# A one-core embedding, attention and mixture-of-experts kernel: the attention residual by tiles of 128 tokens inside the attention loop, with routing steps between its turns

## The chip, the cores and the metric

The kernel runs on one core of a Trainium2 chip. The metric is device time in microseconds (us) for one execution. TensorE (PE) does the matmuls, VectorE (DVE) and ScalarE (ACT) the elementwise work and reductions, GpSimd (POOL) elementwise work and the indirect transfers, SyncE (SP) only issues transfers.

## What is computed

4096 tokens (2 x 2048), width 256, one layer:

```python
h = (U * s @ Vt)[x]                          # factored embedding, 25000 x 64 times 64 x 256
q = relu(layernorm(h) @ Wq.T + bq)           # 16 heads of 16; k and v come from given keys and values (1024)
attn = softmax(q_h @ k_h.T / 4)              # over 1024 keys, for each head
a = attn @ v_h
a = transpose(a, (0, 1, 3, 2)).reshape(B, S, 256)   # (head, channel, position) read as rows of 256
h = h + (a + layernorm(h))
xt = layernorm(h)
probs = softmax(xt @ wg)                     # 8 experts
idx = argmax(probs); locations = cumsum(one_hot(idx)) - one_hot(idx)   # capacity 512 per expert
exp_out = (dispatched xt) @ W_e.T + b_e
h = h + gate * exp_out                       # for the tokens that were kept
```

Because of the transposed reshape, a row of `a` (one token of the residual) holds 256 positions of one channel of one head. One attention block therefore yields whole rows for 128 tokens.

## The kernel before

**Order.** All engines run one program each, written out by hand and tied by semaphores. After a front (embedding, projections of keys, queries and values, some 95 us) come 32 attention blocks, block `i` being one batch, one group of 4 heads and 512 positions. A block has 8 steps `t` of 128 keys. In a step TensorE writes four tiles of plain scores for the row maxima (`maximum`, L764) and two slots of shifted scores (`score`, L776), and multiplies the exponentials of the step before by the values (`pv`, L786). The maxima run 11 steps ahead (`AHEAD`), so the last 11 steps have none. VectorE reduces each maximum tile (`unit`, L1243), with three PSUM banks between the two engines; at the first and third unit of a block it negates and transposes the maxima (L1250, L1256), with two small GpSimd steps between (`split_max`), and SP loads them into the query tile (`load_m`, L302) before the next block starts. ScalarE takes the exponentials (`exps`, L1040) and keeps the accumulated output once per block (`keep_acc`, L1048).

**Slots.** The scores and all other work that borrows the same PSUM banks go through one ordered list:

```python
SEQ += [("S", i, t, 0), ("S", i, t, 1)]
...
if n >= 2:
    pe.wait_ge(sm["slot_done"], n - 1)
```

Slot `n` uses one of two bank pairs, so it waits until ScalarE has emptied slot `n - 2`. Blocks 4 to 7 already carry four inserted embedding groups (`turn_tokens` L671, `embed` L681, kept by ScalarE at L966), blocks 10 to 13 four query projections, block 8 sixteen squares on ScalarE (L977); in block 9 VectorE computes 16 inverse roots between its maxima (`row_scales`, L1169 to L1178).

**Residual and routing.** The attention output goes to memory per pair of blocks (`store_acc`, L345). From block 27 on SP loads denominators, numerators and broadcast inverses in groups `g` of 1024 tokens (`load_den`, `load_num` L390, `load_rdb` L401); VectorE inverts in blocks 30 (L1288) and after the end (L1407). `add_attention(g)` on GpSimd (L558, L560) or `residual(3)` on VectorE (L1314, L1316) adds a group. Then, group after group: statistics (L1323 on), `norm_dve` or `norm_act` (L1332, L1084), `turn_y2` (L852) and `logits` (L860) on TensorE, `shift_logits`, the exponential and `route` with `prefix` (L868) and a chain of eight small additions (L1381), and eight indirect transfers (L604). Group 0 is turned inside block 31:

```python
block_pe(NBLK - 1, extra={2: last_maxima, 5: lambda: logits(0), 7: lambda: prefix(0)})
```

**Experts.** When all 32 row sets have been scattered and the base rows stored, SP loads the rows and the bias of four experts (L458, L460). For each expert TensorE transposes (L915) and multiplies (L923), VectorE adds (L1433, L1439), and GpSimd scatters four tiles to the output (L614); experts 4 to 7 reload the buffers of 0 to 3 once these are stored. The loops of this part are hardware loops of two turns.

## Time and profile before

| | |
|---|---|
| median of 3 runs | 945.28 us (942.26 to 946.84) |
| profiled execution | 945.82 us, of which the span is 944.1 us |
| TensorE busy | 85% of the span |
| VectorE busy | 82% |
| ScalarE busy | 65% |
| GpSimd busy | 24% |
| last maximum reduced | 740.5 us |
| last `pv` over | 792.5 us |
| last scatter to the experts issued | 866.3 us |

The page gives busy times, the chain that ended last and the costliest groups; the timeline gives single instructions with what ended the idle time before them. All times inside the execution are counted from the start of the span.

### The profile page before, as it was taken

What the parts mean: (1) busy time and instruction counts of PE and PEld (TensorE: products, weight loads), DVE (VectorE), ACT (ScalarE), POOL (GpSimd) and SP (SyncE); (2) the same over time, 40 slices, a digit from 0 to 9 for tenths busy, and PEclk for the clock granted to TensorE, in tenths of its full rate; (3) what the DMA queues carried; (4) which work ended last, traced back from release to release, by engine and by line L of the source; (5) the groups of instructions that cost most, each with busy time, mean ns of one, the idle gap of its engine ahead of it and who ended that gap; (6) DMA issues with size and microseconds to landing.
All of it is one profiled execution on the core that took longest, in us unless ns stands there. A gap on an engine that the chain in (4) does not pass through costs nothing.

```text
span 944.1 us, 15600 instructions
## 1 busy us (share of the span) xinstructions
PE 800.4 (85%) x5810; PEld 305.2 (32%) x5810; DVE 777.6 (82%) x1527; ACT 613.5 (65%) x786; POOL 225.3 (24%) x290
## 2 busy tenths in 40 slices
PE   4767999999998999999999999999999748452871
PEld 3433232323222322223222232323222125452661
DVE  3467999999989988899999999999999588651451
ACT  3632688787898888888888888887877723031220
POOL 7122522222110312221111000000000473433363
PEclk9777899999999999999999999999999968555896
DMA  4410324211111202232210101101036782974681
GB/s 154 136 55 15 103 84 146 68 47 62 41 62 40 85 19 99 80 108 75 79 38 22 41 18 55 37 24 40 27 73 92 106 162 94 207 246 147 200 275 54
DMA packets 57066, 82.98 MB, mean 88 GB/s; under 512 B 13749, under 2 KB 40374, under 8 KB 56736
## 3 DMA queue, kind: packets, MB, share of 16 engines
q1 hardware_dynamic: 46976, 58.66, 22.9%
q0 software_dynamic: 7424, 21.88, 6.5%
q10 hardware_dynamic: 2592, 1.45, 0.5%
q8 instruction: 45, 0.74, 0.4%
q14 instruction: 29, 0.24, 0.1%
HBM read 40.15 MB, written 41.75 MB: 87 GB/s over the span
## 4 chain that ended last, share of the span: by engine, by line
PE 69%; DVE 12%; ACT 6%; DMA 4%; issue 4%; POOL 3%; SPq 1%; POOLq 0%; DVEq 0%; ACTq 0%
PE ps L786 24%; PE ps L776 21%; PE ps L764 16%; DVE mx L1243 3%; ACT pay_area L977 2%; ACT probs_area L1040 2%; DMA res_area<-in_L_ffn_b 1%; PE ps L860 1%; POOL out_h L614 1%; PE ps L923 1%; PE ps L700 1%; PE ps L661 1%; PE ps L681 1%; DMA probs_area<-in_L_attn_keys 1%; DVE stats L1323 1%
## 5 line engine op out<-in xcount | busy, mean ns | idle before, releaser
L1243 DVE TENSOR_REDUCE mx<-ps 128x1 f32<-128x512 f32 x1024 | 639.8, 683 | 35.8 <-PE ps L764 34.8
L1040 ACT ACTIVATE probs_area<-ps 128x1024 f32<-128x1024 f32 x512 | 497.9, 1028 | 143.3 <-PE ps L776 143.2
L776 PE MATMUL ps<-qst,kst 64*128 64x512 bf16 x2048 | 270.0, 380 | 13.8 <-ACT early L993 7.5
L786 PE MATMUL ps<-probs_area,vaug 128*32 128x512 f32 x2048 | 273.5, 606 | 1.3 <-ACT acc L1048 0.7
L764 PE MATMUL ps<-kst,qst 64*128 64x512 bf16 x1024 | 230.3, 389 | 12.9 <-DVE mx L1243 12.7
L764 PEld LDWEIGHTS ps<-kst,qst 64*128 64x128 bf16 x1024 | 72.1, 93 | 296.7 <-DVE mx L1243 212.6
L531 POOL CAST mpc<-nmx 128x16 bf16<-128x16 f32 x32 | 6.2, 193 | 555.4 <-DVE nmx L1250 555.4
L776 PEld LDWEIGHTS ps<-qst,kst 64*128 64x128 bf16 x2048 | 95.9, 95 | 120.3 <-ACT probs_area L1040 22.1
L786 PEld LDWEIGHTS ps<-probs_area,vaug 128*32 128x32 f32 x2048 | 40.4, 108 | 65.6 <-issue 63.9
L614 POOL DMA_INDIRECT out_h<-res_area,oidx x32 | 31.7, 992 | 34.9 <-DVEq L1444 26.2
L923 PE MATMUL ps<-res_area,vaug 128*128 128x256 f32 x128 | 32.4, 410 | 5.9 <-ACT vaug L1117 5.9
L1048 ACT ACTIVATE acc<-ps 128x512 f32<-128x512 f32 x32 | 35.3, 1103 | 1.7 <-PE ps L786 1.7
L1117 ACT ACTIVATE vaug<-ps 128x512 f32<-128x512 f32 x16 | 8.8, 595 | 39.5 <-PE ps L915 39.5
L479 POOL DMA_INDIRECT pay_area<-in_L_tok_U,idx x32 | 30.8, 963 | 9.1 <-issue 9.1
L923 PEld LDWEIGHTS ps<-res_area,vaug 128*128 128x128 f32 x128 | 25.5, 204 | 11.6 <-ACT vaug L1117 7.9
L1433 DVE TENSOR_TENSOR res_area<-ps,res_area 128x512 f32<-128x512 f32 x16 | 11.1, 692 | 21.8 <-PE ps L923 21.8
L1053 ACT ACTIVATE ex<-lg 128x64 f32<-128x64 f32 x4 | 1.0, 257 | 42.1 <-DVE lg L1360 42.1
L604 POOL DMA_INDIRECT xd_dram<-pay_area,sidx x16 | 18.0, 1128 | 29.1 <-DVE sidx L1392 24.8
L860 PE MATMUL ps<-wgs,vaug 128*128 128x8 f32 x128 | 23.2, 323 | 1.9 <-ACT vaug L1092 1.9
L860 PEld LDWEIGHTS ps<-wgs,vaug 128*128 128x128 f32 x128 | 22.9, 280 | 3.4 <-ACT vaug L1092 2.6
L957 ACT ACTIVATE early<-ps,srank 128x256 f32<-128x256 f32 x16 | 7.4, 470 | 25.3 <-PE ps L690 25.3
L503 POOL TENSOR_TENSOR early<-early 128x1024 f32<-128x1024 f32 x7 | 14.9, 2123 | 33.2 <-ACT early L993 33.2
(168 smaller groups left out, 521.9 us busy)
## 6 DMA issues: line engine op xcount, KB each, us to landing
qst<-q_dram SPq DMA_DIRECT2D x192, 64.0 KB, 2.3
xd_dram<-pay_area POOLq DMA_DIRECT2D x16, 514.0 KB, 3.9
a_dram<-acc SPq DMA_DIRECT2D x16, 512.0 KB, 2.8
q_dram<-early SPq DMA_DIRECT2D x21, 256.0 KB, 2.2
pay_area<-xd_dram SPq DMA_DIRECT2D x4, 1028.0 KB, 5.7
probs_area<-xd_dram SPq DMA_DIRECT2D x4, 1028.0 KB, 7.7
early<-a_dram SPq DMA_DIRECT2D x32, 128.0 KB, 6.1
kst<-k_dram SPq DMA_DIRECT2D x12, 256.0 KB, 3.7
```

Source lines behind the costliest of these rows:

```text
L479: pool.indirect_dma_start(gemb[:, g, j], None, U, bass.IndirectOffsetOnAxis(ap=idx[:, g * J + j:g * J + j + 1], axis=0)).then_inc(sm[f"row ...
L604: pool.indirect_dma_start(xd_dram, bass.IndirectOffsetOnAxis(ap=sidx[:, g, j:j + 1], axis=0), pay[g][:, j], None, bounds_check=E * CAP - 1 ...
L614: pool.indirect_dma_start(out, bass.IndirectOffsetOnAxis(ap=oidx[:, par, n:n + 1], axis=0), y_out[:, par, n], None, bounds_check=B * S - 1 ...
L764: pe.matmul(ps[:, MAX_BANK + u % NMAX, :], qst[p0:p0 + 64, m % 4, 0, j, st * P:(st + 1) * P], kst[p0:p0 + 64, 0, hj, half * 512:(half + 1) ...
L776: mm = pe.matmul(ps[:, b0 + a, :], kst[p0:p0 + 64, r, hj, t * P:(t + 1) * P], qst[p0:p0 + 64, i % 4, r, j, :], start=(r == 0), stop=(r == 1))
L786: mm = pe.matmul(ps[32 * j:32 * j + 32, PV_BANK, :], vaug[:, hg, (t * HG + j) * 32:(t * HG + j) * 32 + 32], probs[:, 2 * (t % RING) + j // ...
L860: mm = pe.matmul(ps[:, TURN_BANK[g][0], j * E:(j + 1) * E], y2T[g][:, k, j * P:(j + 1) * P], wgs[:, k, :], start=(k == 0), stop=(k == 1))
L923: mm = pe.matmul(o, xe_T[half][:, k, n * P:(n + 1) * P], we_now[:, half, k * H:(k + 1) * H], start=(k == 0), stop=(k == 1))
L977: ins = act.activation(junk[:, x], tile_of(u, x)[2], ACT.Square, bias=nmean[:, col:col + 1], accum_out=ssq[:, col:col + 1])
L1040: act.activation(probs[:, 2 * (t % RING) + j, :], src, ACT.Exp, scale=SCALE).then_inc(sm["slot_done"], 1)
L1048: act.activation(dst, ps[:, PV_BANK, :].rearrange("x (r j p) -> x r j p", r=2, j=2), ACT.Copy).then_inc(sm["acc_ready"], 1)
L1243: dve.tensor_reduce(mx[:, m % 2, col, half:half + 1], ps[:, MAX_BANK + u % NMAX, :], AX.X, ALU.max).then_inc(sm["max_done"], 1)
```

## The change

The output of a block is kept in two copies split so that one transfer per block writes rows of 256 positions (`a_dram` by block). After every fourth block SP fetches its denominators, VectorE inverts 64 columns of them (`invert_unit`) and SP broadcasts them back. Tiles of 128 tokens are then loaded, multiplied and added on GpSimd (`add_attention(k)`), 28 of them inside the attention or right behind the last maximum. For tiles 0 to 15 ScalarE sums and squares one tile in a step, VectorE computes the roots, GpSimd normalizes. TensorE turns two tiles and takes the logits of two in a slot of its own (`("Y", n)`), ScalarE keeps both. Routing goes in four batches of 8, 8, 12 and 4 tiles (`ROUTES`); `prefix` becomes four bf16 matmuls that give the place of every token, so the chain of small additions goes. Batch 0 is chosen and placed between maxima and scattered in block 29 to 30; batch 1 behind the last maximum; batches 2 and 3 after the attention. The zeroing of the expert buffer moves to blocks 1 to 8. The expert part is written out, all biases come in one load ahead, and the weights are read where they lie.

```diff
+Y_AT = {(23, 1): 0, (23, 3): 1, (23, 5): 2, (23, 7): 3, (24, 1): 4, (27, 1): 5, (27, 3): 6, (27, 5): 7, (27, 7): 8, (28, 1): 9}
+Y_AT.update({(31, n + 4): n + 10 for n in range(4)})
+P_AT = {(28, 3): 0, (30, 7): 1}
+ROUTES = ((0, 8), (8, 8), (16, 12), (28, 4))
...
+SEQ += [("Y", 14), ("Y", 15), ("Y", 16)]
...
-            sp.dma_start(idx[:, :].rearrange("p (b h j) -> p b h j", b=B, j=J),
-                         x.rearrange("b (h p j) -> p b h j", p=P, j=J)).then_inc(sm["idx_loaded"], 16)
+            for a in range(2):
+                sp.dma_start(idx[64 * a:64 * a + 64, :, 0:J - a], x.rearrange("b (h p j) -> p (b h) j", p=64, j=J)[:, :, a:]
+                             ).then_inc(sm["idx_loaded"], 16)
...
+            def load_att(u):
+                sp.wait_ge(sm["rden_stored"], 16 * (u + 1))
+                for n in range(NSB):
+                    k = NSB * u + n
+                    if k >= 4:
+                        sp.wait_ge(sm["h2_ready"], k - 3)
+                    load_parts(k, 0)
+                    sp.dma_start(att(k, 1), rd_dram[u, n].rearrange("x j c -> (x j) c").unsqueeze(1).broadcast_to([2 * HG, DH, H])
+                                 ).then_inc(sm[f"att_loaded{k % 4}"], 16)
...
+            def block_sp(i):
+                if 2 <= i < 29:
+                    store_acc(i - 2)
...
+                if i == 28:
+                    load_att(5)
+                    store_acc(27)
+                    load_den(6)
...
+                if i == 30:
+                    sp.wait_ge(sm["scattered"], 16 * 8)
+                    sp.wait_ge(sm["base_stored"], 16 * 20)
+                    load_att(6)
+                    store_acc(29)
+                    load_att_last(28)
+                    bases(20, 4)
+                if i == 31:
+                    load_att_last(29)
+                    store_acc(30)
+                    load_att_last(30)
+                    bases(24, 4)
+            store_acc(31)
+            load_att_last(31)
...
+                if m == 29:
+                    add_unit(5)
+                    scatter(0)
+            add_unit(6)
+            pool.wait_ge(sm["scattered"], 16 * 8)
+            scatter(1)
+            add_attention(28)
+            add_attention(29)
+            scatter(2)
+            scatter(3)
...
+            def turn_y(n):
+                tiles, turned = YT.get(n, ()), YT.get(n - 1, ())
...
+                b0 = open_slot(("Y", n))
+                for a, k in enumerate(tiles):
+                    for h in range(KC):
+                        mm = pe.transpose(ps[:, b0, (KC * a + h) * P:(KC * a + h + 1) * P], pay_rows(k)[:, 0, h * P:(h + 1) * P], ident[:, :])
+                if turned:
+                    pe.wait_ge(sm["slot_done"], SLOT["Y", n - 1] + 1)
+                for a, k in enumerate(turned):
+                    for h in range(KC):
+                        mm = pe.matmul(ps[:, b0 + 1, a * E:(a + 1) * E], y2T[(n - 1) % 2][:, a, h], wgs[:, h, :], start=(h == 0), stop=(h == 1))
...
+                for x in range(2):
+                    dst = acc[:, i % 2].rearrange("c (p j r x) -> c x r j p", j=2, r=2, x=2)[:, x]
+                    src = ps[:, PV_BANK, :].rearrange("c (r j x p) -> c x r j p", r=2, j=2, x=2)[:, x]
+                    ins = act.activation(dst, src, ACT.Copy)
...
+            SUMS_IN = {17: 0, 18: 1, 19: 2, 21: 3}
+            SQUARES_IN = {20: 0, 23: 1}
...
+            INVERT_AT = {(12, 0): 0, (12, 2): 1, (16, 4): 2, (20, 4): 3, (24, 8): 4, (28, 8): 5, (31, 2): 6}
...
+                    if m in (23, 26) and 4 <= v < 9:
+                        next(roots)
...
+                    if (m, v) in ((28, 19), (28, 27), (29, 3), (29, 11)):
+                        next(chosen)
+                    if (m, v) == (30, 2):
+                        place(0, loc[:, 0:8])
...
+            dve.wait_ge(sm["slot_done"], SLOT["Y", 9] + 1)
+            for _ in choose(1):
+                pass
+            take_stats(16, 0, 8)
+            place(1, loc[:, 8:16])
+            take_stats(24, 8, 4)
+            statistics(16, 12)
+            norm(16, 12, 3)
+            invert_tile(28)
+            invert_tile(29)
+            invert_tile(30)
+            add_attention(30)
+            take_stats(28, 0, 3)
+            statistics(28, 3)
+            norm(28, 3, 4)
+            dve.wait_ge(sm["slot_done"], len(SEQ))
+            for _ in choose(2):
+                pass
+            place(2, ps[:, 3, 0:12 * E].rearrange("p (k e) -> p k e", k=12))
+            invert_tile(31)
+            add_attention(31)
...
+            place(3, ps[:, 7, 0:4 * E].rearrange("p (k e) -> p k e", k=4))
```

## Rows read from the trace of the kernel before

**Rows 1.** Windows: each engine's busy time in five stretches, granted clock, DMA share, GB/s.

```profile
600.00:700.00 100.00, 100.00 (x804) 29.68 (x802) 99.92 (x171) 81.64 (x86) 2.07 (x10) 1.00 0.13 39
740.00:768.00 28.00, 10.35 (x84) 2.02 (x80) 17.85 (x42) 10.87 (x12) 18.48 (x6) 0.73 0.87 114
793.00:868.00 75.00, 37.12 (x185) 35.21 (x183) 39.23 (x166) 16.20 (x32) 33.74 (x32) 0.55 0.69 203
868.00:944.00 76.00, 41.24 (x192) 33.29 (x192) 27.41 (x64) 13.05 (x24) 31.74 (x32) 0.79 0.54 179
```

**Rows 2.** Timeline, one plain step: start us, us, engine, line.

```profile
727.60 0.39 PE L764 MATMUL ps<-kst,qst 64*128 64x512 bf16 x2
728.47 1.94 ACT L1040 ACTIVATE probs_area<-ps 128x1024 f32<-128x1024 f32 x2 [0.55 <-PE ps L776]
730.09 0.39 PE L764 MATMUL ps<-kst,qst 64*128 64x512 bf16 x2
```

**Rows 3.** Timeline, a step with a reciprocal; a step of block 9 with root steps.

```profile
705.51 0.39 PE L764 MATMUL ps<-kst,qst 64*128 64x512 bf16 x2
705.85 0.94 DVE L1288 RECIPROCAL early<-early 96x128 f32<-96x128 f32 x1
708.70 0.39 PE L764 MATMUL ps<-kst,qst 64*128 64x512 bf16 x2
...
297.50 0.39 PE L764 MATMUL ps<-kst,qst 64*128 64x512 bf16 x1
302.28 0.39 PE L764 MATMUL ps<-kst,qst 64*128 64x512 bf16 x2
```

**Rows 4.** Timeline, block 4: the embedding matmuls in a slot of their own.

```profile
192.73 1.13 PE L681 MATMUL ps<-pay_area,early 64*128 64x256 f32 x8
193.70 0.38 PE L764 MATMUL ps<-kst,qst 64*128 64x512 bf16 x2
195.53 0.60 PE L776 MATMUL ps<-qst,kst 64*128 64x512 bf16 x4 [1.02 <-ACT res_area L966]
```

**Rows 5.** Timeline: transposes and logits, fast (the first two rows) and slow.

```profile
792.43 1.97 PE L852 MATMUL ps<-ident,pay_area 128*128 128x128 f32 x16
778.73 3.74 PE L860 MATMUL ps<-wgs,vaug 128*128 128x8 f32 x32
...
836.60 3.65 PE L852 MATMUL ps<-ident,probs_area 128*128 128x128 f32 x16 [0.67 <-ACT probs_area L1084]
840.93 6.99 PE L860 MATMUL ps<-wgs,vaug 128*128 128x8 f32 x32 [0.69 <-ACT vaug L1092]
```

**Rows 6.** Timeline: the output kept in block 23, and the `pv` that waits for it.

```profile
487.68 1.09 ACT L1048 ACTIVATE acc<-ps 128x512 f32<-128x512 f32 x1
488.97 1.06 PE L786 MATMUL ps<-probs_area,vaug 128*32 128x512 f32 x8
```

**Rows 7.** Timeline: first step without maxima, four steps on, the stall.

```profile
740.04 1.04 PE L776 MATMUL ps<-qst,kst 64*128 64x512 bf16 x8
748.39 1.04 PE L776 MATMUL ps<-qst,kst 64*128 64x512 bf16 x8
768.19 3.65 PE L852 MATMUL ps<-ident,pay_area 128*128 128x128 f32 x16 [17.22 <-DVEq L1335]
```

**Rows 8.** Timeline: VectorE beside GpSimd, each way.

```profile
754.15 4.49 POOL L558 TENSOR_TENSOR early<-early,vaug 128x2048 f32<-128x2048 f32 x1 [3.77 <-DMA vaug<-rd_dram]
754.25 4.42 DVE L1133 TENSOR_SCALAR rstd<-ri 128x8 int32<-128x8 int32 x1
```

**Rows 9.** Groups by form: busy us, mean ns of one.

```profile
L977 ACT ACTIVATE pay_area<-res_area,nmean 128x256 f32<-128x256 f32 x32 | 16.0, 526 | 2.5 <-DVE nmean L1160 2.4
L1407 DVE RECIPROCAL early<-early 32x512 f32<-32x512 f32 x1 | 3.3, 3348 | 0.3 <-DVE res_area L1332 0.3
L1365 DVE TENSOR_REDUCE c<-ex 128x8 f32<-128x64 f32 x4 | 0.9, 220 | 1.2 <-ACT ex L1053 1.0 <-DVE pay_area L1332 0.3
L1323 DVE BATCH_NORM_STATS2 stats<-pay_area 128x6 f32<-128x256 f32 x16 | 5.4, 413 | 8.9 <-POOL pay_area L560 8.9
L1332 DVE TENSOR_SCALAR pay_area<-pay_area,mv,rstd 128x256 f32<-128x256 f32 x16 | 5.3, 409 | 0.0
```

**Rows 10.** Timeline: SP's loads behind block 28, and the load of maxima next.

```profile
702.48 7.51 SPq L390 DMA_DIRECT2D early<-a_dram  x16
722.60 2.24 SPq L302 DMA_DIRECT2D qst<-mrow  x4
```

**Rows 11.** The chain that ended last, from the last scatter to the first expert.

```profile
864.07 0.98 POOL xd_dram L604
865.36 2.78 DMA xd_dram<-probs_area,sidx
868.16 0.38 SPq L458
868.58 6.12 DMA res_area<-in_L_ffn_b
874.75 1.98 PE ps L915 x8
```

**Rows 12.** Timeline: an expert's last step on VectorE and the scatter behind it.

```profile
884.61 1.67 DVE L1439 SCALAR_TENSOR_TENSOR res_area<-res_area,pay_area 128x256 f32<-128x256 f32 x4 [0.16 <-DVE res_area L1433]
887.25 0.98 POOL L614 DMA_INDIRECT out_h<-res_area,oidx  x1 [20.91 <-DVEq L1444]
```

More of the change, by code:

```diff
@@ new lines, in load_att_last, with store_base, bases @@
+            def load_att_last(k):
+                sp.wait_ge(sm["h2_ready"], k - 3)
+                acc_landed(k)
+                load_parts(k, 0)
+                load_parts(k, 1)
+            def store_base(k):
+                if k < 16:
+                    sp.wait_ge(sm["h2_summed"], k + 1)
+                else:
+                    sp.wait_ge(sm["h2_ready"], k + 1)
+                sp.dma_start(out_rows(k), pay_rows(k)[:, 0, H:2 * H]).then_inc(sm["base_stored"], 16)
+            def bases(k, n):
+                for x in range(n):
+                    store_base(k + x)
@@ new lines, in _ @@
+                for n in range(ZERO_PARTS // 8 * (m - 2), min(ZERO_PARTS, ZERO_PARTS // 8 * (m - 1))):
+                    rows = E * CAP // ZERO_PARTS
+                    pool.dma_start(xd_dram[n * rows:(n + 1) * rows].rearrange("(p j) h -> p (j h)", p=P), zeros
+                                   ).then_inc(sm["zeroed"], 16)
+                if m == 16:
+                    add_unit(0)
+                if m == 17:
+                    add_unit(1)
+                if m == 18:
+                    add_unit(2)
@@ L856, in logits @@
[L856 to L869 removed]
+            pv(NBLK - 1, TT - 1)
@@ L892, in _, with turn_last @@
-            pe.wait_ge(sm["sidx_ready"], 1)
-            turn_y2(2)
-            prefix(1)
-            logits(2)
-            prefix(2)
-            pe.wait_ge(sm["sidx_ready"], 2)
-            turn_y2(3)
-            logits(3)
+            def turn_last(k, bank):
+                pe.wait_ge(sm["y2v_ready"], k - 15)
+                for h in range(KC):
+                    mm = pe.transpose(ps[:, bank, (k % 2 * KC + h) * P:(k % 2 * KC + h + 1) * P], pay_rows(k)[:, 0, h * P:(h + 1) * P], ident[:, :])
+                mm.then_inc(sm["tT_ready"], 1)
@@ new lines, in logits_last @@
+            def logits_last(k, kept):
+                pe.wait_ge(sm["tT_kept"], kept)
+                for h in range(KC):
+                    mm = pe.matmul(ps[:, 2, (k - 28) * E:(k - 27) * E], y2T[k // 2 % 2][:, k % 2, h], wgs[:, h, :], start=(h == 0), stop=(h == 1))
+                return mm
+            pe.wait_ge(sm["slot_done"], len(SEQ))
+            for k in (28, 29):
+                turn_last(k, 0)
+            turn_last(30, 1)
+            logits_last(28, 1)
+            logits_last(29, 1)
@@ new lines, in _ @@
+            pe.wait_ge(sm["sidx_ready"], len(ROUTES))
+            for e in range(E):
+                par, half = e % 4, e % 2
+                pe.wait_ge(sm[f"x_loaded{par}"], 16 * (e // 4 + 1))
+                if e >= 2:
+                    pe.wait_ge(sm[f"y_free{half}"], e // 2)
+                for k in range(KC):
+                    for n in range(4):
+                        mm = pe.transpose(ps[:, 2 * half + k, n * P:(n + 1) * P], x_load[par][:, n, k * P:(k + 1) * P], ident[:, :])
+                    mm.then_inc(sm["xT_ready"], 1)
+                pe.wait_ge(sm["xT_kept"], 2 * e + 2)
+                for n in range(4):
+                    o = ps[:, 4 + 2 * half + n // 2, (n % 2) * H:(n % 2 + 1) * H]
+                    for k in range(KC):
+                        mm = pe.matmul(o, xe_T[half][:, k, n * P:(n + 1) * P], we_T[:, e, k * H:(k + 1) * H],
+                                       start=(k == 0), stop=(k == 1))
+                    if n % 2:
+                        mm.then_inc(sm[f"e_ready{half}"], 1)
@@ new lines, in _, with take_stats, statistics @@
+            t_chain = Chain(dve, sm["s_chain"])
+            def take_stats(k0, j0, n):
+                for j in range(n):
+                    dve.wait_ge(sm["h2_ready"], k0 + j + 1)
+                    t_chain.mark(dve.bn_stats(stats[:, j0 + j, :], pay_rows(k0 + j)[:, 0, H:2 * H]))
+            def statistics(k0, n):
+                dve.wait_ge(sm["s_chain"], t_chain.n)
+                for j in range(n):
+                    t_chain.mark(dve.bn_aggr(mv[:, j, :], stats[:, j, :]))
+                dve.wait_ge(sm["s_chain"], t_chain.n)
+                for _ in inverse_roots(hrstd[:, k0:k0 + n], mv[:, 0:n, 1], 1.0, "hrstd_ready"):
+                    pass
@@ new lines, in norm, with invert_tile @@
+            def norm(k0, n, batch):
+                dve.wait_ge(sm["hrstd_ready"], batch)
+                for j in range(n):
+                    k = k0 + j
+                    dve.tensor_scalar(pay_rows(k)[:, 0, 0:H], pay_rows(k)[:, 0, H:2 * H], mv[:, j, 0:1], hrstd[:, k:k + 1],
+                                      ALU.subtract, ALU.mult).then_inc(sm["y2v_ready"], 1)
+            def invert_tile(k):
+                dve.wait_ge(sm[f"att_loaded{k % 4}"], 32 * (k // 4 + 1))
+                dve.reciprocal(att(k, 1), att(k, 1)).then_inc(sm["den_inverted"], 1)
```

852 lines of the change are left out of this document (410 added, 442 removed).

## The prediction, on record before the changed kernel ran

> **What bounds the kernel now.** I read the busy shares by stretch first, then the timeline of single steps, then the chain that ended last. In the middle of the attention TensorE is busy for 100.00 and VectorE for 99.92 of 100 us, ScalarE for 81.64, at the full clock of 2.4 GHz [rows 1]. A plain step takes 730.09 - 727.60 = 2.49 us, in which ScalarE idles 0.55 [rows 2]. What is put on TensorE or VectorE here costs nearly its length: the reciprocal of 0.94 made its step 3.19 us, 0.70 more, so VectorE has 0.24 us to spare in a step [rows 3]. From 740.04 the steps have no maxima and take (748.39 - 740.04)/4 = 2.09 us; then TensorE stands still for 17.22 us, because group 0 has to be added, measured and normalized first [rows 7]. In the 75 us behind the attention no engine is busy much above half, and the clock averages 0.55 of full [rows 1]: it is a chain, group behind group, whose last scatter lands at 868.16; the experts take the rest, 944.1 - 868.16 = 75.9 us [rows 11].
>
> **The attention up to the last maximum.** The first step without maxima starts at 740.0. To this I add:
>
> 1. Inverses. From 3.35 us for 512 columns [rows 9] and 0.94 for 128 [rows 3], a column costs 6.3 ns; 64 cost 0.54, and 0.30 after the spare. Seven are 2.1; the four old ones were 2.8: -0.7.
> 2. Roots, two chains like that of block 9, whose step took 4.78 instead of 2.49 us [rows 3]: +4.6; the two means 0.1.
> 3. `choose(0)`, 14 instructions at 0.22 [rows 9] to 0.25 with the hand-over, 3.2 us with the short ones, in four steps: +2.2. `place(0)`, 8 of them: +1.8.
> 4. Ten Y slots. Four transposes are 1.97/16 x 4 = 0.49 us, eight logit passes 3.74/32 x 8 = 0.94 [rows 5]. In the embedding slot TensorE lost 193.70 - 192.73 = 0.97 and then 1.02 more, waiting for four activations of ScalarE [rows 4]. A Y slot has two activations, about half, so I add 0.32 for the wait and hand-over: 1.75 with both parts (six of them), 0.5 with transposes alone (two), 1.0 with logits alone (two): +13.5. Bounds: 11.4 with no wait, 21.6 with the full 1.02 on each. I take the value near the lower one, as the slot is nearest to half an embedding slot.
> 5. Prefix slot 0 and its exponential: +0.5, between nothing (ScalarE's idle time) and 1.
> 6. ScalarE. A sum or square is 0.53 us [rows 9] in a step with 0.55 idle [rows 2]. Four a block disappear. Eight a block with the kept output are 8 x (1.94 + 0.53) + 1.2 = 21.0 us against 19.9: +1.0 for block 20; in block 23 the Y slots cover it.
> 7. The kept output in two halves ends later than 1.09 us; the `pv` that waits for it comes 0.20 us after the end [rows 6]. Two halves cost one more fixed part. I take 0.5 in all, between 0 and 31 x 0.1 = 3.
> 8. GpSimd in block 28 to 29. It adds four tiles (about 5 us by 4.49/2048 x 256 = 0.56 for each of eight instructions [rows 8], behind loads that take some 6), then scatters eight at 865.36 - 864.07 = 1.29 us: 10.3 [rows 11]. That is 21.4 us from the maxima of block 29, against 7.5 steps and `place(0)`, 20.5, until it must split the next ones: VectorE waits, +0.5, at most 3.
> 9. Two loads instead of one ahead of the keys: +0.4, an SP issue as at 868.16 [rows 11], at least 0.
>
> Sum: -0.7 + 4.7 + 4.0 + 13.5 + 0.5 + 1.0 + 0.5 + 0.5 + 0.4 = 24.4. The last maximum's step now starts at T = 764.4 instead of 740.0.
>
> **From T to the end of the attention.** Eleven steps of 2.09 are 23.0, with the prefix slot, four Y slots (Y10 0.5, three of about 1.6) and the last `pv` waiting for its exponential, about 30.5: 794.9. The stall of 17.22 goes. What can be late next is Y10 (step 4 of block 31, T + 17.4). VectorE before it: turning the maxima 1.4, `choose(1)` to T + 4.7, eight statistics at 0.34 (their rows overlap) to T + 7.4, `place(1)` to T + 9.6, four statistics when GpSimd has added tiles 24 to 27 (loads issued from T + 3.7, added by T + 12.5), 12 aggregates and roots to T + 17, first two norms T + 17.7. It just meets.
>
> Here GpSimd and VectorE work side by side. In the trace a VectorE instruction of 8 columns took 4.42 us, as long as the GpSimd addition that began 0.10 us ahead of it [rows 8]. The Trainium skill, "SBUF — State Buffer", section "Who interferes with whom", says so: of a GpSimd instruction and a VectorE one with two operands there or in a two-port mode, the second waits out the whole of the first. By that rule, with pieces of 0.56 us, `place(1)` would lose up to 2 us and Y10 would stall as long; by the sum above it loses nothing.
>
> **Behind the attention.** Y14, Y15 and Y16 each need the one before kept: 5.7 us, to T + 36.2. Then `choose(2)` (15 instructions, 4 us) beside three tiles turned and their logits, by now at the slow clock (3.65/16 a transpose, 6.99/32 a pass [rows 5]), to T + 40.3, prefix to T + 41.5, `place(2)` to T + 43.2. GpSimd scatters 12 tiles (15.4 us) to T + 59, and tile 31 must be placed by then: its output is kept at T + 32, in memory and back by T + 39, inverted (256 columns, 1.7 us) at T + 45, added, measured, normalized by T + 49.4 (a norm is about 0.4 [rows 9]), turned, logits and routing to T + 56.5. It is ready 2.5 us early. Four more scatters and the landing of 2.8 [rows 11] end at T + 67 = 831.4, against 868.2: -36.8.
>
> **The experts.** The first expert waited 6.6 us, its bias load being the last [rows 11]; without it about 1.0 less. From VectorE's end (886.28) to the scatter (887.25) lie 0.97 us [rows 12]; without the loop registers about 0.4, twice on the path, and 0.5 for the bias behind each reload: in all -2.5, between 0 and -4.
>
> Span: 944.1 - 36.8 - 2.5 = 904.8; with the 1.7 us around it 906.5. The profiled execution lies 0.5 above the median: **906 us**.
>
> **Rivals.** (a) As summed: 898 to 914; chance 0.50. (b) The chains behind T are later: the wait between GpSimd and VectorE, at Y10 and again from T + 21 on, where tile additions 28 and 29 stand behind the eight scatters on GpSimd while VectorE waits for them; or tile 31 misses the scatter queue. Each microsecond past the spare ones counts in full; 8 to 14 us: about 918; 0.22. For it: the 2.5 us spare at tile 31 and none at Y10. Against it: all other links have 4 us. (c) The insertions into the attention cost double, since VectorE and TensorE are both full and ScalarE empties every slot: 24 us more, about 930; 0.14. For it: the full wait of the embedding slot [rows 4]; against it: T and Y slots have half of its activations. (d) Slower: SP's queue. `load_m(i + 1)` must be issued as soon as the maxima are turned, and from block 15 on up to twelve loads and stores with waits of their own stand before it. If they are late by 2.5 us in each of 16 blocks the 39 us are gone, and more make it slower: 955; 0.07. From 2.4 us a block it decides. Against it: 16 loads (7.51 us) behind block 28 left the next load of maxima at 722.60, on time [rows 10]. (e) No change, the chain being as long and only begun elsewhere: 0.02. (f) Better than 898, because GpSimd's scatters and the Y slots overlap more: 0.05.
>
> **Numbers.** 906 us, range 897 to 931: it holds (a), (b) and most of (c), 0.8. A difference of 0.5% (4.7 us) is what can be told from none. Faster 0.90, same 0.03, slower 0.07.
>
> **What would show it.** In the changed profile: the first step without maxima at 764 (750 would say that Y slots hide, 788 rival (c)); a Y slot making its step 1.75 us longer; a step with roots 2.3; no wait of TensorE above 3 us in block 31; last `pv` near 795; the twelve scatters of batch 2 and four of batch 3 back to back from about 808; first expert near 837. If the scatters have a gap, or TensorE waits for `y2v_ready`, it is (b). If TensorE waits for the row of maxima at block starts, it is (d). I would be wrong above all by the slots: sixteen of them lie on a path with nothing to hide them.

## The result and the profile after

| | before | changed |
|---|---|---|
| median of the runs, us | 945.28 (942.26 to 946.84) | 939.55 (936.34 to 943.21) |
| profiled execution, us (span) | 945.82 (944.1) | 936.34 (934.5) |
| ratio to before, 95% interval | | 0.9932 [0.9905, 0.9959] |

The change makes the kernel faster, by 0.7%: 6 us where 39 were predicted. 939.55 lies outside the range of 897 to 931.

Four windows of the changed kernel, cut at its own stages: the middle of the attention, the last blocks, the chain behind the attention, the experts. Columns as in [rows 1].

```profile
600.00:700.00 100.00, 98.55 (x784) 34.31 (x783) 92.92 (x178) 78.31 (x102) 12.15 (x26) 1.00 0.17 49
764.00:798.00 34.00, 30.26 (x228) 9.31 (x224) 17.65 (x75) 25.11 (x34) 15.58 (x20) 0.95 0.50 138
798.00:858.00 60.00, 17.59 (x100) 15.00 (x96) 22.12 (x88) 8.84 (x20) 17.20 (x18) 0.59 0.55 153
858.00:934.00 76.00, 41.83 (x192) 34.22 (x192) 27.63 (x64) 8.79 (x16) 32.01 (x32) 0.79 0.50 166
```

Against [rows 1], the middle of the attention looks much the same. The stall of TensorE is gone, but the 60 us behind the attention hold even less work than the 75 us had: TensorE 17.59 of 60, VectorE 22.12, GpSimd 17.20. No engine bounds that stage. The chain that ended last says what does (start us, us, what; the answer to [rows 11]):

```profile
794.15 7.32 DMA a_dram<-acc
...
808.22 8.69 DMA a_dram<-acc
...
818.30 26.81 DMA kst<-in_L_ffn_W
...
845.15 1.97 PE ps L978 x8
847.19 0.04 PE ps L910
...
852.89 5.13 DMA xd_dram<-pay_area,sidx
858.04 5.55 DMA pay_area<-xd_dram
```

It is a chain of transfers. Two stores of an accumulator (256 KB) land after 7.32 and 8.69 us. The load of the expert weights (2 MB) takes 26.81 us, and TensorE stands at it with `turn_we((0, 1))` (L978), behind which `prefix(3)` (L910) is queued; so the last four scatters have to wait. SP's queue, in the timeline (L384 loads of attention tiles, L366 accumulator, L408 residual stores, L495 weights, L497 bias, L503 expert input):

```profile
775.30 6.45 SPq L408 DMA_DIRECT2D out_h<-early  x4
781.87 12.24 SPq L384 DMA_DIRECT2D pay_area<-a_dram  x2
794.15 0.46 SPq L366 DMA_DIRECT2D a_dram<-acc  x1
801.52 1.20 SPq L384 DMA_DIRECT2D pay_area<-a_dram  x2
802.77 5.41 SPq L408 DMA_DIRECT2D out_h<-early  x4
808.22 2.60 SPq L366 DMA_DIRECT2D a_dram<-acc  x1
816.96 1.29 SPq L384 DMA_DIRECT2D pay_area<-a_dram  x2
818.30 0.46 SPq L495 DMA_DIRECT2D kst<-in_L_ffn_W  x1
818.80 26.29 SPq L408 DMA_DIRECT2D out_h<-pay_area  x4
845.13 2.56 SPq L497 DMA_DIRECT2D res_area<-in_L_ffn_b  x1
858.04 0.92 SPq L503 DMA_DIRECT2D pay_area<-xd_dram  x2
```

An issue takes 0.5 to 0.6 us when the queue is free. The two loads of tile 29 took 12.24 together, four stores of the residual 26.29. Taken one by one (ns, shortest, median, longest; first and last start), the first of the two loads took 10.73 us and the second 1.47:

```profile
L384 SPq DMA_DIRECT2D pay_area<-a_dram x2: 1469/6098/10728, 781.9 to 792.6; - x2
```

The profile puts 9.0 us of this down to GpSimd's addition of tile 28. But the one semaphore that the first load waits for is `h2_ready` at 26, tile 25 added, and that addition (L617) was over at 775.65; the addition of tile 28 ends at 790.88 and is the 29th. So it is the issue itself that was held. These are lines of the changed code; `x` comes first in the view of the output, and it has two values:

```
def out_rows(k):
    return out[SB * (k // NSB):SB * (k // NSB) + SB].rearrange("(p j x) h -> j x p h", j=NSB, x=2)[k % NSB]
...
sp.dma_start(out_rows(k), pay_rows(k)[:, 0, H:2 * H]).then_inc(sm["base_stored"], 16)
```

The kernel before stored its residual with `"(p j) h -> p j h"`, `p` = 128 first, 1 MB at a time.

**How profiles are compared here.** The copies of the accumulators on ScalarE mark the blocks. From profile to profile the distance between two of them repeats to 0.1 us where no edit touches it, but for a few jumps of about 1.5 us, in block 2 of up to 6.5, and for block 21, which with the stores of two halves came out anywhere from 23.9 to 26.2 us; the first copy comes anywhere from 117.9 to 122.3. So below I give times behind the copy of accumulator 31, the end of the attention. For a kernel whose tail is untouched (the stores of tiles 8 to 11 a block later) the end came 138.4 us behind the copy, for the changed one 136.3, so 2 us in one profile say little. The column "load" is when the first expert's input is asked for, "end" the end of the span; the ratio is that of medians, to executions of the kernel before taken together with it.

| kernel | residual stores | load | end | ratio to before |
|---|---|---|---|---|
| before | 1 MB, 128 rows first | 75.6 | 151.5 | 1 |
| changed | by tile, 2 halves first | 59.8 | 136.3 | 0.9932 [0.9905, 0.9959] |
| prefix(3) first | " | 61.9 | 139.9 | 0.9955 [0.9931, 0.9980] |
| weights early | " | 56.6 | 131.9 | 0.9892 [0.9856, 0.9928] |
| stores of 20 to 27 later | " | 67.3 | 143.8 | 1.0012 [0.9980, 1.0044] |
| scatter(0) later | " | 64.7 | 140.4 | 0.9927 [0.9898, 0.9957] |
| expert loads first | " | 49.4 | 133.9 | 0.9906 [0.9872, 0.9939] |
| stores in the gap | " | 63.7 | 147.5 | 1.0064 [1.0033, 1.0095] |
| stores of 8 to 11 later | " | 63.3 | 138.4 | one execution, 943.16 us: no ratio |
| all of these | " | 62.6 | 147.0 | 0.9992 [0.9967, 1.0018] |
| unit stores | by unit, 2 halves first | 64.6 | 139.5 | 0.9947 [0.9916, 0.9977] |
| **halves** | by unit and half, 64 rows first | 40.1 | 115.8 | 0.9710 [0.9678, 0.9742] |
| halves, weights | " | 39.1 | 114.5 | 0.9683 [0.9649, 0.9718] |
| halves, all | " | 36.9 | 113.3 | 0.9657 [0.9609, 0.9705] |

### The profile page after: what moved, and what is told of

Read it like the earlier page. It is cut to its first block, busy times and chain, and to the rows that moved or that the text cites. A ratio compares the mean times of both kernels' runs of the same rounds, so it can differ in the third digit from the quotient of the medians.

```text
span 934.5 us, 15730 instructions
## 1 busy us (share of the span) xinstructions
PE 792.4 (85%) x5810; PEld 291.6 (31%) x5810; DVE 748.3 (80%) x1462; ACT 623.2 (67%) x887; POOL 252.8 (27%) x374
## 4 chain that ended last, share of the span: by engine, by line
PE 66%; DMA 10%; ACT 6%; DVE 6%; issue 5%; POOL 4%; SPq 2%; POOLq 0%; ACTq 0%; DVEq 0%
PE ps L874 23%; PE ps L864 20%; PE ps L852 15%; DVE mx L1364 3%; DMA kst<-in_L_ffn_W 3%; ACT pay_area L1080 2%; DMA a_dram<-acc 2%; ACT probs_area L1143 2%; POOL out_h L702 1%; POOL xd_dram L633 1%; PE ps L1025 1%; PE ps L788 1%; PE ps L749 1%; PE ps L769 1%; DMA probs_area<-in_L_attn_keys 1%
## 5 line engine op out<-in xcount | busy, mean ns | idle before, releaser
L864 PE MATMUL ps<-qst,kst 64*128 64x512 bf16 x2048 | 274.1, 381 | 14.8 <-ACT early L1096 7.5
L852 PE MATMUL ps<-kst,qst 64*128 64x512 bf16 x1024 | 233.2, 391 | 19.8 <-DVE mx L1364 18.4
L1025 PE MATMUL ps<-kst,vaug 128*128 128x256 f32 x128 | 33.3, 419 | 6.2 <-ACT vaug L1244 6.2
L1152 ACT ACTIVATE acc<-ps 128x256 f32<-128x256 f32 x64 | 35.3, 668 | 0.8 <-PE ps L874 0.8
L1025 PEld LDWEIGHTS ps<-kst,vaug 128*128 128x128 f32 x128 | 26.3, 211 | 12.1 <-ACT vaug L1244 8.3
L614 POOL TENSOR_TENSOR early<-early 128x256 f32<-128x256 f32 x24 | 17.5, 729 | 42.4 <-DMA early<-rd_dram 42.4
L633 POOL DMA_INDIRECT xd_dram<-pay_area,sidx x20 | 19.7, 986 | 20.1 <-DVE sidx L1440 14.6
L1508 DVE RECIPROCAL pay_area<-pay_area 128x256 f32<-128x256 f32 x4 | 7.0, 1749 | 17.3 <-DMA pay_area<-a_dram 17.3
L978 PE MATMUL ps<-ident,kst 128*128 128x128 f32 x32 | 6.4, 373 | 15.9 <-DMA kst<-in_L_ffn_W 15.7
```

Of the source, the lines that this page charges most:

```text
L614: pool.tensor_tensor(att(k, 0), att(k, 0), att(k, 1), ALU.mult).then_inc(sm["num_scaled"], 1)
L633: pool.indirect_dma_start(xd_dram, bass.IndirectOffsetOnAxis(ap=sidx[:, k:k + 1], axis=0), pay_rows(k)[:, 0], None, bounds_check=E * CAP - ...
L852: pe.matmul(ps[:, MAX_BANK + u % NMAX, :], qst[p0:p0 + 64, m % 4, 0, j, st * P:(st + 1) * P], kst[p0:p0 + 64, 0, hj, half * 512:(half + 1) ...
L864: mm = pe.matmul(ps[:, b0 + a, :], kst[p0:p0 + 64, r, hj, t * P:(t + 1) * P], qst[p0:p0 + 64, i % 4, r, j, :], start=(r == 0), stop=(r == 1))
L1025: mm = pe.matmul(o, xe_T[half][:, k, n * P:(n + 1) * P], we_T[:, e, k * H:(k + 1) * H], start=(k == 0), stop=(k == 1))
L1152: ins = act.activation(dst, src, ACT.Copy)
```

## The experiments

**First round: the links of the chain one by one.** The edits, each alone on the changed kernel:

```
# prefix(3) first
+ prefix(3, 7).then_inc(sm["pre_ready"], 1)
  pe.wait_ge(sm["we_loaded"], 16)
  turn_we((0, 1))
- prefix(3, 7).then_inc(sm["pre_ready"], 1)
```

> The changed kernel with one edit: TensorE's matmuls of prefix(3) stand ahead of its wait for the expert weights, where they stood behind it. Theory (the weights hold the last routing): prefix(3) no longer starts at 846.9 but right behind choose(3), near 832, the last four scatters follow batch 2 without a gap (about 834.5 to 839.5) and land near 845. The experts' first load then waits for the stores of the residual ahead of it in SP's queue, which were issued up to 845, so it goes out near 848 to 850 in place of 858.0, and the time falls by 7 to 10 us, to 930 to 933. Rival (the weights are only the last of several things that end together; the transfers behind SP's queue would hold the experts anyway): the scatters move but the first load stays within 3 us of 858, and the time stays above 936.

```
# weights early, in block 29 (experts 6 and 7 stay where all eight were)
+ sp.wait_ge(sm["pv_done"], TT * 28)
+ sp.dma_start(we_load[:, 0:6], We[0:6].rearrange("e (c p) h -> p e c h", p=P)).then_inc(sm["we_loaded"], 16)
```

> The changed kernel with one edit: the weights of experts 0 to 5 (1.5 MB) are loaded in block 29, when their place in the keys' tile is free, and those of 6 and 7 where all eight were loaded. TensorE's order stays. Theory (the weights hold the last routing and fill the queue behind them): turn_we((0,1)) runs at once near 829.5 for some 2 us, prefix(3) near 833, last scatters by 840, landed near 845; the stores of tiles 28 to 31 and the bias are no longer held behind 2 MB, so the first expert load goes out near 845 to 846 and the time falls by 11 to 13 us, to 927 to 929. Rival (1.5 MB in block 29 delays the maximum rows of block 30 or the attention tiles, and gives back what it saves): the first step without maxima moves from 763.9 to 767 or later and the time falls by less than 7 us.

```
# stores of tiles 20 to 27 later
- bases(20, 4)      # block 30, behind load_att_last(28)
- bases(24, 4)      # block 31, behind load_att_last(30)
  load_att_last(31)
+ bases(20, 8)
```

> The changed kernel with one edit: the stores of the residual of tiles 20 to 27 to the output leave their places between the attention loads of tiles 28 to 31 and go behind the load of tile 31. Theory (the order in SP's queue makes the tile chain late): tile 29's load goes out near 775.5 and the accumulator of tile 30 near 776.7, ahead of the scatters of batch 1, where they went at 781.9 and 794.2; VectorE's reciprocals of 29 and 30 no longer end at 802 and 805 but before 795; choose(2) starts near 800 in place of 812.8, place(2) ends near 807 in place of 818.4. The weights go out earlier too, behind 1 MB of stores, so prefix(3) is at about 838 to 842 in place of 846.9 and the time falls by 5 to 9 us, to 931 to 934. Rival (the DMA engines' total traffic beside the scatters is the limit, and an order changes nothing): tile 30's reciprocal still ends after 800, choose(2) starts after 809, and the time stays within 2 us of 939.6.

```
# scatter(0) later
  if m == 29:
      add_unit(5)
-     scatter(0)
+ if m == 30:
+     scatter(0)
```

> The changed kernel with one edit: the eight scatters of batch 0 are issued behind split_max(30) in place of ahead of it. Theory (in block 29 POOL's scatters hold split_max(30), VectorE waits 3.1 us in turn_max, and TensorE's maxima and the next block wait for it): VectorE's wait goes, block 29's step total falls from 6.2 us over a plain block to 1 to 3 us (a part of it is the clock at half rate behind the gap), and the first step without maxima is 3 to 5 us earlier than 763.9. What of it reaches the end is less certain, as the tile chain behind it waits for transfers: 0 to 4 us, 936 to 939.6. Rival (the 6.2 us are the 10-odd choose and place operations on VectorE and the clock): the block stays at 5 us or more over a plain one.

What came out: each edit did to its own link what was expected of it, and the end did not follow, or by little. With `prefix(3)` first the sixteen scatters of batches 2 and 3 went out in one row, 823.54 to 843.7, and yet the expert input was asked for 61.9 us behind the attention, no earlier than before the edit. This is its chain there:

```profile
821.95 3.20 DMA pay_area<-a_dram
825.18 1.76 DVE pay_area L1508
827.88 12.46 SPq L408
840.38 12.14 SPq L408
852.56 11.20 DMA out_h<-pay_area
863.83 6.67 DMA pay_area<-xd_dram
```

Two of the four residual stores were held 12 us each in their issue, and the last, 128 KB, landed 11.20 us later; the scatters were under way beside them (DMA share 1.01 from 825 to 852). The theory, 7 to 10 us gained, was wrong, and the claim that the weights are *the* cause fell with it; its rival, that the queue would hold the experts anyway, came nearer. With early weights 11 to 13 us were expected; the end came 4.4 us sooner (131.9 against 136.3), and the intervals of the two ratios overlap. The store of tile 31 held the experts there for 28.13 us. With the stores of tiles 20 to 27 moved back, tile 30 was indeed early and batch 2's scatters began 13.0 us behind the attention in place of 21.0, but the eight moved stores then took 32.42 us of SP's queue, and the tail was 7.5 us longer, where 5 to 9 us were to be gained. With scatter(0) later, block 29 fell from 6.2 to 1.5 us over a plain block, as expected, and the tail gave 4.1 back (140.4), a part of which may be the spread of profiles.

**Second round.** I still thought in orders: that the stores hold the experts, so they should stand elsewhere. The third edit below also exchanges the areas of the expert inputs (experts 0 to 2 get those that don't overlap the rows of tiles 28 to 31).

```
# expert loads first: with prefix(3) first and the weights early
  sp.wait_ge(sm["scattered"], NBLK * 16)
+ load_expert(0); bias; load_expert(1)
  bases(28, 4)
+ load_expert(2)
```

> The two edits before it together (prefix(3) ahead of the wait for the weights; the weights of experts 0 to 5 loaded in block 29), and a third: the areas of the expert inputs are taken in another order, so that expert 0's, 1's and 2's don't lie on the rows of tiles 28 to 31, and their loads and the bias go out ahead of and between the stores of the residual of tiles 28 to 31, which the first load waited for. Times behind the copy of the last accumulator, which makes profiles comparable: the first expert load went out 59.8 us behind it in the changed kernel, 61.9 with prefix(3) first, 56.6 with early weights. Theory (there are two holders behind each other, the weights and then these stores, which crawl beside the scatters of batch 2): the load goes out when the last four scatters have landed, 48 to 51 us behind the accumulator, and the time is about 0.98 of before, 6 to 9 us under early weights alone. Rival (the DMA engines are full until then, so that the scatters themselves land late and the expert input, once it is asked for, takes the time that the stores took): the first matmul of expert 0, 62.2 us behind the accumulator with early weights alone, comes within 2 us of that, and the ratio stays at 0.987 or above.

```
# stores in the gap: that, and
  store_acc(31)
+ bases(20, 8)
  load_att_last(31)
```

> The kernel with the expert loads first, and the stores of the residual of tiles 20 to 27 moved from between the attention loads to the gap behind the store of accumulator 31. When they were moved behind the load of tile 31, the scatters of batch 2 began 13.0 us behind the last accumulator in place of 21.0, but the stores and the weights then crawled beside the scatters. Theory (that gain was real and was eaten by the transfers behind): batch 2's scatters begin 13 to 15 us behind the accumulator, all sixteen are issued by 36, the first expert load goes out by 43, and the time is 6 to 8 us under the kernel with the loads first, about 0.973 of before. Rival (the stores merely shift the crowding and tile 31 becomes late by them, as they are ahead of its load): the last four scatters come 6 us or more behind the first twelve, and the gain is under 3 us.

> The kernel before it in this list, with batch 0's scatters behind split_max(30) (which took 4.7 us out of block 29, and gave 4.1 us back behind the attention) and the residual stores of tiles 8 to 11 one block later (below). Theory (block 29's gain was lost only since the tail was bound by crowded transfers): with the tail cleared the 4.7 us reach the end, and 2 us of block 21 too: 4 to 7 us under the kernel before it in the list, about 0.967 of before. Rival (the gain is lost because batch 0's scatters now run into the loads of tiles 24 to 28, whatever the tail): the time is within 2 us of the kernel before it in the list.

> The changed kernel with one edit: the stores of the residual of tiles 8 to 11 go out in block 21 in place of block 20. The time from the copy of accumulator 20 to that of 21, 24.5 us in the changed kernel, is 4.5 over a plain block; the roots explain 2.3. Theory (the row of negated maxima for block 22 is asked for late, since the queue is behind these stores and behind the query loads that follow them): TensorE's wait for that row goes, and the block falls to 2.2 to 2.8 over a plain one. Rival (all of it is VectorE's roots beside POOL's additions and the clock): it stays above 4.

The expert load went out 49.4 us behind the attention, 7 sooner, but the end did not follow (133.9 against 131.9, no more than the spread): GpSimd's first result scatter needs those stores landed and came at 873.04, and the input of the third expert, asked for behind them at 864.36, took 10.56 us. The stores in the gap, expected to gain 6 to 8 us, made it 14 us worse, and tile 31 became late by them, as the rival said; here they can be seen alone. From 808 to 818 the DMA engines had nothing else to do. This is SP's queue, then some of it as the chain has it, then the window of five of those microseconds (last three columns: clock, DMA share, GB/s):

```profile
805.19 16.78 SPq L408 DMA_DIRECT2D out_h<-early  x8
822.08 18.57 SPq L384 DMA_DIRECT2D pay_area<-a_dram  x2
```
```profile
810.56 2.62 SPq L408
813.23 2.62 SPq L408
815.90 2.67 SPq L408
```
```profile
810.00:815.00 5.00, 4.36 (x22) 3.75 (x21) 3.52 (x17) 1.04 (x3) 0.00 (x0) 0.50 0.14 48
```

A store took 2.62 us at a DMA share of 0.14: 0.14 x 16 = 2.2 engines busy, and 128 KB / 2.62 us = 50 GB/s. A store by tile keeps two of the sixteen DMA engines busy, and two is the slowest dimension of its view of the output. The kernel with all edits together was no better than before the change, 0.9992. The step that its theory gave, 4 to 7 us under the kernel with the stores in the gap, did come (0.9992 against 1.0064, some 7 us; block 29 fell from 26.3 to 22.2), so its rival was wrong; the level of 0.967 did not, since the kernel that it builds on had not gained but lost. In block 21 the theory was right, in one profile: with the stores of tiles 8 to 11 out of the way the block fell from 4.5 to 2.4 us over a plain one, the 2.3 of the roots. With the halves below it takes 22.4 us too, though those stores stand in block 20 as in the changed kernel.

**Third round: the engines.** Bytes and places stay, the slowest dimension changes:

```
# halves (unit stores: one dma_start with x first, for all 128 rows)
  rows = out[SB * (k // NSB):SB * (k // NSB) + SB].rearrange("(p j x) h -> x p j h", j=NSB, x=2)
  for x in range(2):
      sp.dma_start(rows[x], pay_rows(k, NSB)[64 * x:64 * x + 64, :, H:2 * H]).then_inc(sm["base_stored"], 16)
```

> The changed kernel with one edit: the stores of the residual to the output, one a tile with the two halves of 64 partitions as the slowest dimension of the output's side, become two a unit of four tiles, each with 64 rows slowest. Bytes are the same. New theory (the stores by tile run on 2 of the 16 DMA engines, and all that is queued behind them waits for these two): where eight such stores stood alone in the queue they took 2.63 us each at a DMA share of 0.14, 2.2 engines of 16, and 48 GB/s. With 64 rows slowest they spread over 16 engines: a unit goes out in under 3 us in place of 10.5, tile 29's attention load is no longer held for 10 us, choose(2) starts 8 to 14 us behind the last accumulator in place of 14.6, tile 28 to 31's stores no longer stretch over 26 us beside the weights, block 21 falls by about 2 us, and the time to 0.975 to 0.983 of before, 922 to 929 us against 945. Rival (the DMA engines' total traffic beside the scatters, or the order of the queue, is what holds it): the ratio stays within 0.003 of the changed kernel's 0.993. The Trainium skill, DMA: Bandwidth & Descriptors, in its section on why a DMA increments its semaphore by 16, states that the number of engines is the largest up to 16 that divides the slowest dimension of both sides, 2 for these stores and 16 for the halves; the theory's numbers don't rest on it.

> A control: the stores of the residual go out as one a unit of four tiles (8 in place of 32), but with the two halves slowest, as the stores by tile had. Theory (engines): nothing gained, the bytes still run through two engines; 512 KB a unit take about 10.5 us at 48 GB/s, and the ratio is within 0.005 of the changed kernel's 0.993. Rival (the number of transfers and their issue is what costs): it gains as much as the halves do.

> The halves, prefix(3) ahead of the wait for the weights and the weights of experts 0 to 5 loaded in block 29. Theory (the weights do hold prefix(3), as first thought, but removing that shows only when the stores no longer stand behind them): 8 to 14 us under the halves alone, since prefix(3) follows choose(3) and the sixteen last scatters go in one row. Rival (with the halves the weights land in time by themselves, or the engines stay full behind the scatters): within 3 us of the halves alone.

> All edits tried so far, with the halves: prefix(3) first, early weights, expert loads ahead of the stores of tiles 28 to 31, stores of tiles 20 to 27 in the gap behind accumulator 31, those of tiles 8 to 11 a block later, batch 0's scatters behind split_max(30). Without the halves these edits gave 0.9992 of before. Theory (each of them was right and was eaten by the stores on two engines): 4 to 10 us under the halves with early weights, 0.955 to 0.965 of before. Rival (they collide with each other whatever the stores' engines): above the halves with early weights.

The halves alone: 918.7 us, 0.971 of before, better than the expected 0.975 to 0.983. The control, with a quarter of the stores but still two halves first, 0.9947, the same as by tile within the intervals. So it is the engines, not the number of transfers. SP's queue with the halves, and with the control below it:

```profile
779.42 1.26 SPq L408 DMA_DIRECT2D out_h<-early  x2
782.89 1.30 SPq L384 DMA_DIRECT2D pay_area<-a_dram  x2
784.24 0.45 SPq L366 DMA_DIRECT2D a_dram<-acc  x1
790.35 1.22 SPq L384 DMA_DIRECT2D pay_area<-a_dram  x2
791.61 1.22 SPq L408 DMA_DIRECT2D out_h<-early  x2
803.63 0.36 SPq L366 DMA_DIRECT2D a_dram<-acc  x1
805.80 1.28 SPq L384 DMA_DIRECT2D pay_area<-a_dram  x2
807.13 0.45 SPq L491 DMA_DIRECT2D kst<-in_L_ffn_W  x1
817.30 1.23 SPq L408 DMA_DIRECT2D out_h<-pay_area  x2
```
```profile
779.70 0.58 SPq L407 DMA_DIRECT2D out_h<-early  x1
782.50 15.79 SPq L384 DMA_DIRECT2D pay_area<-a_dram  x2
798.34 0.67 SPq L366 DMA_DIRECT2D a_dram<-acc  x1
805.63 1.22 SPq L384 DMA_DIRECT2D pay_area<-a_dram  x2
807.23 0.59 SPq L407 DMA_DIRECT2D out_h<-early  x1
807.87 7.81 SPq L366 DMA_DIRECT2D a_dram<-acc  x1
```

No issue is held any more: the first load of tile 29, held 10.73 us in the changed kernel and 15.07 in the control, is one of a pair that takes 1.30. The clearest pair is accumulator 31, 256 KB. It goes out at 803.63 and its first load at 805.80, so it landed within 2.17 us, where it took 8.69 in the changed kernel. There it stood behind four stores by tile, no scatter ran beside it, and the DMA share from 805 to 810 was 0.13, two engines of sixteen. Its own view has 128 partitions slowest. So a wide transfer waits for narrow ones ahead of it. The Trainium skill, "DMA: Bandwidth & Descriptors", section "Why a DMA increments its semaphore by 16 and not by 1", states the rule: a DMA from SP uses the largest number of engines, up to 16, that divides the slowest dimension of both sides, and its semaphore is full only when each has finished. The shares of 0.14 and 0.13 and the control agree with it. It also says that these are always the lowest-numbered engines, by which stores with few engines would meet each other; no run here shows which engines they were.

The weights, 2 MB, need more care. They landed after 10.3 us with the halves and after 27.0 with the control, but the place is not the same: with the halves they go out 8.3 us ahead of batch 2's first scatter, with the control 0.6 and in the changed kernel 0.9 ahead of it. The windows, first of the changed kernel and then of the halves, show sixteen engines busy either way, in the first with weights and scatters, in the second with weights alone:

```profile
825.00:830.00 5.00, 1.71 (x6) 1.22 (x6) 2.31 (x14) 0.44 (x2) 3.78 (x5) 0.50 1.08 303
810.00:815.00 5.00, 3.20 (x17) 2.85 (x16) 3.57 (x19) 0.80 (x3) 0.00 (x0) 0.50 1.02 340
```

That scatters beside a load are enough to double it is shown where no store by tile is near. The early load of 1.5 MB in block 29 took 8.5 us with the stores by tile and 7.8 with the halves; with batch 0's scatters moved beside it (all edits), 17.5 and 16.8. In the kernel before, with eight scatters and a store of 1 MB beside it, the load of 2 MB took 19.7 us. And with stores by tile on both sides of it but batch 2's scatters over (stores of 20 to 27 later), it took 14.1. From the page's DMA issues (the last number is us to landing), the kernel before and all edits with the halves:

```profile
kst<-in_L_ffn_W SPq DMA_DIRECT2D x1, 2048.0 KB, 19.7
kst<-in_L_ffn_W SPq DMA_DIRECT2D x1, 1536.0 KB, 16.8
```

So the narrow stores cost the weights their place: they are issued behind the load of tile 31, which waits for accumulator 31, and so they ran into the scatters. How much of the 26.8 us the four stores by tile issued right behind them added, no run isolates.

With the halves, early weights and `prefix(3)` first are worth 1.3 us of the tail (115.8 to 114.5; the ratios' intervals overlap): the rival, within 3 us of the halves alone (918.70 and 916.02), was right, since weights that go out ahead of the scatters are there in time. All edits together, which gave 0.9992 with stores by tile, give 0.9657 with the halves, 912.68 us, the best kernel of this study. Scatter(0) later keeps its gain there (block 29: 2.0 over a plain block, in place of 6.2). That they would come to 0.955 to 0.965, and 4 to 10 us under the third kernel, was a little too much: 912.68 against 916.02, and the intervals overlap.

## Why the prediction was wrong

In us; each row is the distance to the row above. The last column is the kernel with the halves.

| from, to | predicted | changed | halves |
|---|---|---|---|
| start to T, first step without maxima | 764.4 | 763.87 | 768.05 |
| to the copy of accumulator 31 | 30.5 | 34.4 | 34.4 |
| to the first scatter of batch 2 | 13.1 | 21.0 | 13.0 |
| to the first scatter of batch 3 | 15.4 | 29.8 | 15.4 |
| to all landed, expert input asked for | 8.0 | 9.0 | 11.7 |
| to the end | 73.4 | 76.5 | 75.7 |
| span | 904.8 | 934.5 | 918.3 |

**The attention up to T was right**, and it was the part that I feared most. Block by block, over a plain one:

- Y slots 0 to 3 in block 23: predicted 0.5 + 3 x 1.75 = 5.75, measured 5.1. Roots and Y4 together in block 24: 2.3 + 1.0, measured 3.3. Y5 to Y9, prefix(0) and `choose(0)` in blocks 27 and 28: predicted 9.5, measured 7.7. Rival (c), insertions at double cost, is refuted.
- The kept output in two halves costs nothing: 35.3 us on ScalarE for all blocks, before and after.
- Item 8, GpSimd late with the split of the maxima, was priced at 0.5, at most 3, with `place(0)` at 1.8. The scatters ran to 742.7 and VectorE waited:

```profile
743.23 0.21 DVE L1377 STREAM_TRANSPOSE mrow<-mpc 128x32 bf16<-128x32 bf16 x1 [3.14 <-POOL mpc L589]
744.48 1.20 PE L852 MATMUL ps<-kst,qst 64*128 64x512 bf16 x2 [3.05 <-DVE mx L1364]
```

  The wait was just above my bound, and the block cost 6.2 in place of 2.3; moving the scatters took 4.7 of it away.
- Rival (d), SP's queue late with the maxima, happened in one block, 21, for 2.1 us, not in sixteen.
- In all the blocks up to T are 26.0 longer than those of before where I had 24.4. The total agreed to 0.5 us only because this execution reached its first accumulator copy 2.2 us sooner than that of before.

**T to the end of the attention**: 3.9 too short. TensorE waited 2.03 us for Y10, where my schedule "just met" (rival (b)'s place). GpSimd's additions of tiles 24 to 27 ended at T + 15.3 where I had T + 12.5: they took 0.73 us each and not 0.56, which is 1.4 of it. The wait between GpSimd and VectorE that I had feared for `place(1)` could not arise: it was over at 772.54, just as the first of these additions began (772.49). The other 1.9 of the 3.9 stay open.

```profile
783.98 0.66 PE L891 MATMUL ps<-ident,early 128*128 128x128 f32 x4 [2.03 <-DVE early L1503]
```

**The step that failed is "Behind the attention".** It has the scatters and the arithmetic, which the halves show to be right within 0.1 us (13.0 and 15.4), but of the transfers only tile 31's, "in memory and back by T + 39", and one landing of 2.8. Two kinds that stand in the same queue have no term at all: the stores of the residual by tile, and the expert weights, behind which TensorE's order puts `prefix(3)`. What that left out: 7.9 us up to batch 2 (tile 29's first load held for 10.7, accumulator 31 landing after 8.69), and 14.4 between batches 2 and 3 (the weights' 26.81). Accumulator 30, which took 7.32, is not of these: with the halves its loads still wait 6.1 us for it (784.24 to 790.35), beside batch 1's scatters; it only goes out sooner. Both terms are nil with the halves and stay with the control, so both follow from the stores on two engines: the first directly, the second by way of the weights, which they push in among the scatters. Of the miss of 29.7 us in the span, these are 22.3; the others are 3.9 before, 3.1 in the experts, 1.0 in landing, -0.5 at T.

My rival (b) had the right place, "tile 31 misses the scatter queue", and a price of 8 to 14 us; it came to 22, and for another cause. Rival (d) looked at SP's queue but only at the loads of maxima, and at the number of issues (0.4 to 0.6 us each), not at what each keeps busy. Two rows that could have warned me were at hand. The stores of before, 1 MB each, landed after 11.8 us at best, where 1 MB at 50 GB/s would take 21, so they had more than two engines; the diff changed their view as well as their size, and I read the size. And the weights of before took 19.7 us among scatters, a price that I put at nothing.

**The experts**: -2.5 predicted, +0.6 measured (76.5 against 75.9). The halves have 75.7. The first expert starts 5.7 us behind its load, in place of 6.6, so the bias was worth 0.9; the other 1.5, which I gave to the loop and to the reloads, did not come. No run tried this part alone, and it stays open where that went.

The last four scatters landed 7.90 us after the last issue with the halves, 2.78 before [rows 11]. There sixteen follow each other where eight did; that the engines are fuller is likely (DMA share 0.95 from 820 to 842 us), and no run isolates it.

## What to carry to other kernels

When a change cuts a transfer into smaller ones, look at the slowest dimension of both views, not only at the bytes and the number of issues: with two there, 128 KB kept two engines busy for 2.6 us and made what stood behind it in the queue wait, wide transfers too (256 KB: 8.69 us in place of 2.17). Before a slow landing is put down to them, look at what ran beside it: a load among scatters took twice its time without any such store. In a chain of transfers, moving one piece tells little while another crowds the same engines; seven edits of the order gave between 0.989 and 1.006, and one edit of the view 0.971. When a queue's issue takes 2.6 or 12 us in place of 0.6 and the DMA share is low, suspect few engines before you suspect the order.

## What the runs showed of the hardware that I had not expected

- SP's issue itself is held when its transfers pile up on two engines: 10.73 us for one 128 KB load whose semaphore had long been given (12.24 for the pair, L384 at 781.87); with the halves the pair took 1.30.
- The same 2 MB load landed after 10.3 us with no scatter beside it for most of its way, 19.7 among eight scatters and a wide store of 1 MB, and 26.8 to 27.0 among twelve with such stores about.
- The distance between blocks that no edit touches repeats to 0.1 us from profile to profile, save for single jumps of mostly 1.5 us and for block 21; what like kernels differ by up to the end of the attention is in those, in block 2 and in the first 120 us. So a stage is better compared from a mark at its own start than from the start of the span.
